# A fourth PSUM sum bank for the first layer of a graph network, with bank numbers made for each layer

## The edit

Layer one gets four banks of sums, and layer two keeps three. The projection's `ps_u` is no longer a bank of its own but lies in `ps_t`, with two new waits on TensorE for it. The bank numbers of the two layers now differ, so `bank_of` works them out once for each row that it fills, in place of once for two rows; the rows that tell ScalarE what to copy and where exist twice as well. In layer one, ScalarE waits before each copy for its own copy of two runs before.

```diff
--- before.py
+++ after.py
@@ -69,8 +69,9 @@
 MAGIC = 1.5 * 2.0 ** 23
 RUN_SHIFT = (RUN * P).bit_length() - 1
 assert 1 << RUN_SHIFT == RUN * P
-SUM_BANKS = 3
-NOWHERES = SUM_BANKS - 1
+BANKS_OF = (4, 3)
+NOWHERES = 2
+FLUSH_AT = (32, 64)
 NOWHERE = 100000.0
 NO_NODE = 1000.0
 EXP_SET = "natural_log_exp_and_others"
@@ -695,7 +696,7 @@
 
             blocks = block_row[:, 1:RUNS + 1]
             last, here, turn = flags[:, 0, 0:RUNS], flags[:, 1, 0:RUNS], bank_row[:, :]
-            for_flush = step_info[32:33, 0:2 * RUNS].rearrange("p (g k r) -> p g k r", k=2, r=PER)
+            flush_rows = [step_info[at:at + 1, 0:2 * RUNS].rearrange("p (g k r) -> p g k r", k=2, r=PER) for at in FLUSH_AT]
 
             def for_pe(row, k, first):
                 every = step_info[row:row + 1, :].rearrange("p (e k r) -> p e k r", k=3, r=PER)
@@ -706,15 +707,16 @@
 
             def bank_of(block, *infos):
 
-                seq.mark(nc.vector.tensor_scalar(turn, block, -(SUM_BANKS - 1) / 2.0, 1.0 / SUM_BANKS, ALU.add, ALU.mult))
-                seq.wait()
-                seq.mark(nc.vector.tensor_scalar(turn, turn, MAGIC, None, ALU.add))
-                seq.wait()
-                seq.mark(nc.vector.tensor_scalar(turn, turn, -MAGIC, -float(SUM_BANKS), ALU.add, ALU.mult))
-                seq.wait()
-                seq.mark(nc.vector.tensor_tensor(turn, turn, block, ALU.add))
-                seq.wait()
-                for info in infos:
+                for banks, info in zip(BANKS_OF, infos):
+                    seq.wait()
+                    seq.mark(nc.vector.tensor_scalar(turn, block, -(banks - 1) / 2.0, 1.0 / banks, ALU.add, ALU.mult))
+                    seq.wait()
+                    seq.mark(nc.vector.tensor_scalar(turn, turn, MAGIC, None, ALU.add))
+                    seq.wait()
+                    seq.mark(nc.vector.tensor_scalar(turn, turn, -MAGIC, -float(banks), ALU.add, ALU.mult))
+                    seq.wait()
+                    seq.mark(nc.vector.tensor_tensor(turn, turn, block, ALU.add))
+                    seq.wait()
                     seq.mark(nc.vector.tensor_scalar(info, by_group(turn), 512.0, None, ALU.mult))
 
             seq.mark(nc.vector.tensor_tensor(last, blocks, block_row[:, 2:RUNS + 2], ALU.not_equal))
@@ -726,13 +728,14 @@
             seq.wait()
             seq.mark(nc.vector.scalar_tensor_tensor(here, blocks, -1.0, last, ALU.add, ALU.add))
             seq.wait()
-            bank_of(here, for_flush[:, :, 0, :])
+            bank_of(here, *(row[:, :, 0, :] for row in flush_rows))
             dve.wait_ge(s["shaped"], 2)
             seq.mark(nc.vector.tensor_tensor(here, blocks, nowhere, ALU.subtract))
             seq.wait()
             seq.mark(nc.vector.tensor_tensor(here, here, last, ALU.mult))
             seq.wait()
-            seq.mark(nc.vector.tensor_tensor(for_flush[:, :, 1, :], by_group(here), by_group(nowhere), ALU.add))
+            for row in flush_rows:
+                seq.mark(nc.vector.tensor_tensor(row[:, :, 1, :], by_group(here), by_group(nowhere), ALU.add))
 
         @block.scalar
         def _(act):
@@ -934,6 +937,7 @@
         RING = 6
         HOTS = 3 if by_row else 2
         TURNS = 2
+        SUM_BANKS = BANKS_OF[layer]
         rows = st.sb("rows", [P, RING, GROUP, row])
         hot = st.sb("hot", [P, HOTS, GROUP, P])
         hot_t = st.sb("hot_t", [P, TURNS, GROUP * P], BF16)
@@ -992,7 +996,7 @@
         def flush_info(g, engine):
 
             _, found = nc.values_load_multi_w_load_instructions(
-                step_info[32:33, g * 2 * PER:(g + 1) * 2 * PER], engines=(engine,), min_val=0,
+                step_info[FLUSH_AT[layer]:FLUSH_AT[layer] + 1, g * 2 * PER:(g + 1) * 2 * PER], engines=(engine,), min_val=0,
                 max_val=SUM_BANKS * 512, skip_runtime_bounds_check_because="the sort writes them within bounds")
             bank = [nc.s_assert_within(v, 0, (SUM_BANKS - 1) * 512, skip_runtime_bounds_check_because="a bank") for v in found[0:PER]]
             place = [nc.s_assert_within(v, 0, BLOCKS + NOWHERES - 1, skip_runtime_bounds_check_because="a block or none")
@@ -1118,6 +1122,9 @@
                     if j % RUN == RUN - 1:
                         bank, place = info[r], info[PER + r]
                         act.wait_ge(s["summed"], base["summed"] + run + 1)
+                        if SUM_BANKS - 1 > NOWHERES and run >= NOWHERES:
+
+                            act.wait_ge(s["taken"], base["taken"] + run - NOWHERES + 1)
                         nc.scalar.activation(sums_of[:, bass.ds(place * width, width)], banks[:, bass.ds(bank, width)], ACT.Copy)\
                             .then_inc(s["taken"], 1)
                     if j == 1 and g + AHEAD < GROUPS:
@@ -1204,7 +1211,8 @@
     stats = st.sb("stats", [NB, HEADS, 6])
     mean, apart, within = (st.sb(n, [NB, HEADS]) for n in ("mean", "apart", "within"))
     root, newton, scale, bias = (st.sb(n, [NB, HEADS]) for n in ("root", "newton", "scale", "bias"))
-    ps_t, ps_h, ps_u = st.ps("ps_t", [P, 512]), st.ps("ps_h", [P, 512]), st.ps("ps_u", [P, 512])
+    ps_t, ps_h = st.ps("ps_t", [P, 512]), st.ps("ps_h", [P, 512])
+    ps_u = ps_t
     by_q = ps_t[:, 0:FRONT].rearrange("p (q n) -> p q n", n=NB)
     names = ("w_loaded b_loaded g_loaded widened ones_made w_turned w_kept wa_made wa_kept row_made row_known vec act_seq "
              "var_ready is_root scaled is_normed turned is_power is_elu products rows_made stored")
@@ -1345,6 +1353,7 @@
                 ins = pe.transpose((ps_t, ps_h)[q // 2][:, at:at + P], work[:, r, q * P:(q + 1) * P], k["ident"][:, :])
         ins.then_inc(s["w_turned"], 1)
         yield 16
+        pe.wait_ge(s["w_kept"], 1)
         for q in range(KQ):
             for r in range(RQ):
                 pe.matmul(ps_u[:, 2 * q:2 * q + 2], work[:, r, q * P:(q + 1) * P], a_cols[:, r, :], start=r == 0, stop=r == RQ - 1)
@@ -1366,6 +1375,8 @@
             pe.wait_ge(s["is_normed"], 2 * (rank + 1))
             if rank:
                 pe.wait_ge(s["is_elu"], rank)
+            else:
+                pe.wait_ge(s["row_known"], 1)
             for q in range(KQ):
                 ins = pe.transpose(by_q[:, q, :], normed[:, q * P:(q + 1) * P], k["ident"][0:NB, 0:NB])
             ins.then_inc(s["turned"], 1)
```

## What the kernel has to compute

```python
def _gat_layer(x, src, dst, W, b, a, g, beta, N, concat):
    h = x @ W.T + b
    d = W.shape[0]
    s_src = h @ a[:d]
    s_dst = h @ a[d:]
    score = s_src[src] + s_dst[dst]
    e = jnp.exp(-jax.nn.leaky_relu(score, ALPHA))
    h_prime = jax.ops.segment_sum(e[:, None] * h[dst], src, num_segments=N)
    mu = jnp.mean(h_prime, axis=-1, keepdims=True)
    var = jnp.var(h_prime, axis=-1, keepdims=True)
    h_prime = (h_prime - mu) * jax.lax.rsqrt(var + LN_EPS) * g + beta
    return jax.nn.elu(h_prime) if concat else h_prime

# layer one: 8 heads of 64 columns each; layer two: one head of 256 columns
heads = [_gat_layer(embeds, src, dst, W_heads[i], ..., concat=True) for i in range(8)]
x = jnp.concatenate(heads, axis=1)
out = jax.nn.elu(_gat_layer(x, src, dst, W_out, ..., concat=False))

x = x + graph(layernorm(x))
x = x + experts(layernorm(x))   # 8 experts, the top 2 of each node weighted by the router
```

## Baseline

| what | value |
| --- | --- |
| time, median of 3 runs | 5998.59 us (5996.63 to 5999.67) |
| the profiled execution's own time | 5996.51 us |
| its span | 5994.8 us |
| TensorE matmul (PE) busy | 4918.1 us (82%) |
| VectorE (DVE) busy | 4271.7 us (71%) |
| GpSimd (POOL) busy | 3278.9 us (55%) |
| ScalarE (ACT) busy | 2404.8 us (40%) |
| gathers of layer one on POOL (L988) | 1712, 1621.2 us busy |
| matmuls into the banks of layer one (L1174) | 3424, 1727.0 us busy |
| copies out of those banks (L1121) | 856, 513.5 us busy |

### One profiled run, no edit

How to read it: one execution, slowest core, us unless ns; L and a number is a source line. 1 busy time by engine, 2 the same in 40 slices (tenths; PEclk the granted TensorE clock), 3 DMA queues, 4 the chain that set the end, 5 groups by cost and what they waited for, 6 DMA issues and landing times. The chain is left out here.

```text
span 5994.8 us, 96747 instructions
## 1 busy us (share of the span) xinstructions
PE 4918.1 (82%) x21312; PEld 2730.2 (46%) x21312; DVE 4271.7 (71%) x15762; ACT 2404.8 (40%) x6496; POOL 3278.9 (55%) x3459
## 2 busy tenths in 40 slices
PE   5577888888688888888888886788899888898887
PEld 3222222223333333333333332466666666666665
DVE  3588999997788888888888885455555555555553
ACT  1102777774243333333333342233343334333433
POOL 0000000000677777777777774777777777777772
PEclk8788999999899999999999998799999999989998
DMA  2100000000688888888888887555555555555553
GB/s 82 64 1 1 0 0 0 0 0 0 204 241 243 243 243 243 243 243 243 243 244 242 244 243 154 148 137 140 139 138 139 139 138 138 138 139 139 137 135 46
DMA packets 325651, 847.60 MB, mean 141 GB/s; under 512 B 73909, under 2 KB 97661, under 8 KB 325256
## 3 DMA queue, kind: packets, MB, share of 16 engines
q0 software_dynamic: 224256, 690.38, 42.1%
q1 hardware_dynamic: 101000, 152.57, 8.5%
HBM read 816.28 MB, written 26.36 MB: 141 GB/s over the span
## 5 line engine op out<-in xcount | busy, mean ns | idle before, releaser
L988 POOL DMA_INDIRECT out_rows<-table,shared_node_of x1712 | 1636.6, 956 | 575.7 <-issue 486.6
L988 POOL DMA_INDIRECT heads_rows<-table,shared_node_of x1712 | 1621.2, 947 | 560.0 <-issue 474.0
L1174 PE MATMUL heads_banks<-heads_rows,heads_hot 128*128 128x512 f32 x3424 | 1727.0, 630 | 180.1 <-DVE heads_rows L1045 178.6
L1174 PE MATMUL out_banks<-out_rows,out_hot 128*128 128x256 f32 x3424 | 1203.2, 440 | 220.8 <-DVE out_hot L1049 218.6
L1045 DVE TENSOR_TENSOR heads_rows<-heads_rows,heads_ps_k 128x512 f32<-128x512 f32 x1712 | 1156.7, 676 | 1.0
L1121 ACT ACTIVATE sums<-heads_banks x856 | 513.5, 600 | 1332.0 <-PE heads_banks L1174 1331.5
L1174 PEld LDWEIGHTS heads_banks<-heads_rows,heads_hot 128*128 128x128 f32 x3424 | 585.6, 193 | 685.5 <-issue 480.9
L1121 ACT ACTIVATE late_sums<-out_banks x856 | 324.7, 384 | 1356.2 <-PE out_banks L1174 1352.3
L1174 PEld LDWEIGHTS out_banks<-out_rows,out_hot 128*128 128x128 f32 x3424 | 618.4, 206 | 435.5 <-DVE out_hot L1049 206.0
L496 POOL IOTA sort_member<- 1x856 f32 x1 | 4.8, 4766 | 1233.5 <-PE sort_ps_b L883 1233.5
L853 PE MATMUL sort_ps_a<-sort_by_tile,sort_by_lane 125*128 125x367 f16 x1650 | 542.4, 331 | 148.1 <-ACT sort_by_lane L766 83.5
(11 more groups left out here) (345 smaller groups left out, 6301.8 us busy)
## 6 DMA issues: line engine op xcount, KB each, us to landing
heads_lanes<-lane_rows SPq DMA_DIRECT2D x214, 256.0 KB
out_lanes<-lane_rows SPq DMA_DIRECT2D x214, 256.0 KB
heads_rows<-table,shared_node_of POOLq DMA_INDIRECT x1712
out_rows<-table,shared_node_of POOLq DMA_INDIRECT x1712
table<-proj_rows SPq DMA_DIRECT2D x50, 253.9 KB
table<-mid_rows SPq DMA_DIRECT2D x50, 127.0 KB
proj_x_raw<-in_x POOLq DMA_DIRECT2D x5, 1250.0 KB, 15.6
moe_x_raw<-in_x SPq DMA_DIRECT2D x50, 125.0 KB
```

The lines of the kernel that those rows point to most:

```text
L988: nc.gpsimd.indirect_dma_start(out=rows[:, g % RING, j, :], out_offset=None, in_=table[:, :], in_offset=bass.IndirectOffsetOnAxis(ap=node_ ...
L1174: ins = nc.tensor.matmul(banks[:, bass.ds(info[r], width)], hot[:, g % HOTS, j, :], rows[:, g % RING, j, 0:width], start=False, stop=True, ...
```

## Forecast, written ahead of the run

The prediction took POOL's gathers to pace layer one, with VectorE's work at the sort's end on the path. It summed 5998.6 - 7 + 10.7 = 6002 us, 8 times in 10 between 5987 and 6013.

## On the chip

About level: a run takes 0.15% more time than it did.

The changed kernel takes 6005.66 us in the median (6002.64 to 6012.65) where the kernel before takes 5997.11 us beside it (5993.32 to 6003.02). The ratio is 1.0015 with a 95% interval of 1.0009 to 1.002, so it is slower by 0.15%, some 9 us: inside the forecast range, and under 0.2%. The two profiled executions lie 12.7 us apart (5994.8 and 6007.5 us of span), some 4 us more than the medians do.

The account below looks back on a forecast made before the run.

Parts of the forecast that it names:

- place of loss: Before layer one's first gather, where engines stand at the sort's end until VectorE is done: 10.7 us added.
- two terms: Whole kernel: 7 us off through the fourth bank, 10.7 us added before the first gather.
- The cost of the longer tail: VectorE at the sort's end: three bank_of calls of about 3.0 us plus rows of about 1.6 us, 10.7 us.
- The gain of the fourth bank: Layer one: removes TensorE's 16.9 us wait at the clearing matmul for ScalarE's copies; 7 us reach the end.
- Layer one is paced by POOL: Layer one: gathers on POOL set the pace, 1.25 us each, 1712 making 2140 us.
- 4 us that POOL loses: Layer one: gathers from near 1525 to near 3669, 2144 us in all, some 4 us lost to other engines.
- ScalarE's wait for its own earlier copy: Layer one: should cost nothing, since the copy it waits for lies two runs back.
- The small bank's move into that of the transposes: Acts only in the projection's setup; in the strongest way to slower it delays the first projection by another 3 us.

## Looking back

### Why the prediction was right

The forecast was no change, 6002 us with a range of 5987 to 6013; the measured time was 6005.66 us, 0.15% over the kernel before (0.09 to 0.2%). Its place of loss was right, and one of its two terms was not; as the range holds the sum with that term (6002 us) and without it (6009 us), that the time fell inside says nothing for the term.

- **The cost of the longer tail was right.** The forecast priced the repeated bank numbers at 10.7 us, from operations of 0.594 and 1.038 us on a row of 856 numbers, nearly all on the path. In the trace VectorE's tail at the sort's end grew from 18.6 to 29.3 us, 10.7 us, and the first gather starts 1.1 us behind it in both kernels. This is the main cause of the outcome: with three banks in both layers and the bank numbers still made twice, the kernel was as slow (ratio 1.0016), and with four banks and a tail only 3.2 us longer it came back to 1.0002. The Trainium skill's page "VectorE: DVE Perf Modes" (the section on the trn2 errata) gives (N + 151) / 0.96 ns for an fp32 tensor_tensor; for 856 elements that is an estimate of 1049 ns, and the trace's 1038 to 1041 ns agree within about 1%.
- **The gain of the fourth bank was mis-sized: 7 us forecast, nothing measured.** The step that failed is the reading of a row. The profile put 16.9 us of TensorE's idle time before the clears down to ScalarE's copies, and the forecast took that for a wait for a free bank. But the copy named is the one of the run just finished, which the clear doesn't wait for; the copy that it needs had ended at least 1.18 us before TensorE fell idle in all 13 events. What fills 13.0 of the 16.9 us in the trace is TensorE's sequencer loading bank numbers into registers, which a further bank doesn't touch. With four banks the row reads 17.1 us, and with three banks in both layers of the otherwise changed kernel 18.7 us. Without the 7 us the forecast's own sum is 5998.6 + 10.7 = 6009 us; measured against the kernel before beside it, the loss is 5 to 12 us.
- **Layer one is paced by POOL, as forecast.** A gather takes 1.25 us even while the ring is empty, and 1712 of them make 2140 of the 2151 us between the first and the last. That stretch was 2151.1 us before, 2151.8 after, and 2155.0 us in the kernel before without TensorE's clears, which takes 37 us of busy time off TensorE in the layer and left the kernel's time as it was (ratio 0.9994, 0.9985 to 1.0003). So a true wait of 17 us on TensorE, had there been one, would hardly have cost anything here. The forecast's figure of 4 us that POOL loses was too small: the last gather is at 3676.6 us and not near 3669, and POOL loses about 12 us.
- **A general rule doesn't decide it.** The Trainium skill's page "Perfetto Trace Analysis" (Matmul Optimizations) says: "Ensure all 8 PSUM banks are being leveraged to maximize available instruction-level parallelism." The layer used all eight before and after the change, so both kernels keep to it; giving the eighth to the sums in place of the projection's small products brought no time here, because no clear waited for a bank.
- **The rest cost nothing that shows.** ScalarE's wait for its own earlier copy, which exists only with four banks, makes, together with the bank itself, no difference between the kernels with three and four (1.0016 and 1.0015). The small bank's move into that of the transposes was not run alone; it is also in the kernel with four banks and the short tail, which lost 0.02% in all.

### What to carry to other kernels

Before a wait is bought off with another buffer, follow two or three of its events in the timeline: find which use of the buffer the wait really asks for, and whether that use had ended before the engine fell idle; then look for what its sequencer did in that time, which the busy shares and the timeline leave out. Then ask which engine paces the stage, by the spacing of its instructions where nothing can hold it, and not by busy shares: POOL with 76% busy set the pace here, and TensorE with 86% didn't. Small serial work between two stages, with the other engines nearly idle, has no such slack: 10.7 us more of it cost this kernel 5 to 12 us, and 7.5 us less of it gave about 8 us back.

### What the runs showed that I had not expected

The idle time that the profile assigns to ScalarE's copies is independent of the number of banks: 16.9, 17.1 and 18.7 us in three kernels with three, four and three banks. The named releaser was an event that had happened close by, started by TensorE's own last matmul, while TensorE's sequencer was still loading registers. And 143.2 us of clears on TensorE were only 37 us of its busy time, since they overlap the sums behind them; even these 37 us could go from a layer of 2151 us, in which TensorE is busy for 86% of the time, without the layer getting shorter.
